# A graph layer with gathered rows: masks made for two groups at once, gathers dealt anew, a ring of 20

## The diff under test

Masks of an even group and the one after it are made by one VectorE instruction, which waits for the four gathers of both; mask buffers go from 4 to 6 and `eq` buffers from 6 to 8. The groups are dealt anew over the six stages. The ring has 20 row slots instead of 12, and the scratch for dynamic DMA descriptors is set to 4096.

```diff
-R = 12
+R = 20
...
-MB = 4
-EB = 6
+MB = 6
+EB = 8
...
-GATHERS = [50, 52, 76, 78, 78, 64]
+GATHERS = [64, 54, 71, 72, 72, 65]
...
-            def make_mask(g):
+            def make_masks(g):
                 s = G * g % R
-                for t in range(G):
+                for t in range(2 * G):
                     v.wait_ge(gathered[s + t], 16 * (G * g // R + 1))
                 if g >= MB:
-                    v.wait_ge(group_summed, g - MB + 1)
-                v.wait_ge(eq_ready, g + 1)
-                nc.vector.tensor_tensor(mask[:, g % MB, :, :, :],
-                                        eq[:, g % EB, :, None, :].to_broadcast([P, G, MIX, W]),
-                                        ring[:, s:s + G, D:D + MIX][:, :, :, None].to_broadcast([P, G, MIX, W]),
-                                        ALU.mult).then_inc(masks_ready, 1)
+                    v.wait_ge(group_summed, g - MB + 2)
+                v.wait_ge(eq_ready, g + 2)
+                nc.vector.tensor_tensor(mask[:, g % MB:g % MB + 2, :, :, :].rearrange("p g t m w -> p (g t) m w"),
+                                        eq[:, g % EB:g % EB + 2, :, :].rearrange("p g t w -> p (g t) w")[:, :, None, :]
+                                        .to_broadcast([P, 2 * G, MIX, W]),
+                                        ring[:, s:s + 2 * G, D:D + MIX][:, :, :, None]
+                                        .to_broadcast([P, 2 * G, MIX, W]),
+                                        ALU.mult).then_inc(masks_ready, 2)
...
             def prepare_gathers(slot):
                 for g in slot.gathers:
                     starts_g[g] = column(regs_g[g % 8], base_g[:, g:g + 1], N - D0)
-                    if g % 2 == 1 and g + 1 < NG:
-                        make_eq(g + 1)
-                    make_mask(g)
+                    if g % 2 == 0:
+                        make_masks(g)
+                        if g + 2 < NG:
+                            make_eq(g + 2)
...
-    nc = _bacc.Bacc("TRN2", target_bir_lowering=False, num_devices=1)
+    nc = _bacc.Bacc("TRN2", target_bir_lowering=False, num_devices=1, dynamic_dma_scratch_size=4096)
```

## The program it belongs to

```python
h = relu(layernorm(x))
H = gelu(h @ W1.T + b1)
X_src = H[src]
W_tar = gelu(X_src @ WA.T) @ WB.T                      # 4 per edge
agg = segment_sum(X_src[:, :, None] * W_tar[:, None, :], dst, num_segments=6250)
agg = gelu(agg)
out_edge = einsum('ehm,em->eh', agg[dst], W_tar)
agg_node = segment_sum(out_edge, dst, num_segments=6250) / maximum(cnt, 1)[:, None]
out = x + gelu(concatenate([agg_node, H], axis=1)) @ W2.T + b2
```

## Where the time went without the edit

| what | before |
|---|---|
| median of 3 runs, us | 1237.03 (1231.8 to 1238.61) |
| profiled execution, time / span, us | 1235.48 / 1233.7 |
| TensorE busy | 1053.0 us (85%) |
| VectorE busy | 901.9 us (73%) |
| GpSimd busy | 851.9 us (69%) |
| ScalarE busy | 634.3 us (51%) |
| mean granted clock of TensorE | 0.896 |

### Profiler output for the unedited kernel

One profiled execution on the slowest core, in us unless ns is written; L12 is line 12 of the kernel. 1 busy time (PEld: TensorE's weight loads), 2 busy tenths in 40 slices (PEclk: granted clock), 3 DMA queues, 4 the chain that ended last, 5 costly groups with the idle time before them and its releaser, 6 DMA issues.

```text
span 1233.7 us, 26415 instructions
## 1 busy us (share of the span) xinstructions
PE 1053.0 (85%) x7416; PEld 743.9 (60%) x7416; DVE 901.9 (73%) x2876; ACT 634.3 (51%) x1498; POOL 851.9 (69%) x910
## 2 busy tenths in 40 slices
PE   4957776658999998999799899889899989779987
PEld 3744333337778766677576676667676765446644
DVE  8648998884888687898487888668788866263275
ACT  6977766535455465676276667456566540000033
POOL 5437775555777777777777777777777777767445
PEclk9975666668999999999899999989899999889979
DMA  6335554447777755565655556555555667866632
GB/s 217 127 118 177 182 176 158 154 141 218 203 204 213 203 160 155 155 171 166 177 161 160 162 153 169 160 157 165 145 161 161 163 195 213 189 184 186 196 25 88
DMA packets 100422, 205.73 MB, mean 167 GB/s; under 512 B 29570, under 2 KB 48336, under 8 KB 99611
## 3 DMA queue, kind: packets, MB, share of 16 engines
q1 hardware_dynamic: 74804, 146.92, 40.0%
q0 software_dynamic: 25472, 57.11, 18.8%
HBM read 171.73 MB, written 32.22 MB: 165 GB/s over the span
## 4 chain that ended last, share of the span: by engine, by line
PE 42%; DVE 16%; POOL 13%; issue 12%; DMA 8%; ACT 5%; DVEq 3%; SPq 0%; ACTq 0%; POOLq 0%
PE ps L1581 20%; POOL q L780 13%; PE ps L1528 10%; PE ps L1547 7%; DMA q<-node_table,src_g 6%; DVE big L1338 3%; DVE big L1197 3%; PE ps L1531 2%; DVE q L1206 2%; DVE big L1184 2%; DVE mask L1172 2%; PE ps L1586 2%; DVEq L1154 2%; ACT big L823 1%; DMA out_dram<-q 1%
## 5 line engine op out<-in xcount | busy, mean ns | idle before, releaser
L780 POOL DMA_INDIRECT q<-node_table,src_g x796 | 780.5, 981 | 294.6 <-issue 214.4
L1581 PE MATMUL ps<-big,q 128*128 128x298 bf16 (+2 forms) x2940 | 528.9, 301 | 8.2 <-DMA q<-product_parts 7.6
L896 ACT ACTIVATE hot_b<-iota_b,q 128x128 bf16<-128x128 bf16 x848 | 270.0, 389 | 245.4 <-PE ps L1547 245.1
L1528 PE MATMUL ps<-mask,q 128*128 128x96 f32 x1592 | 275.2, 300 | 93.5 <-DVE mask L1172 90.3
L1581 PEld LDWEIGHTS ps<-big,q 128*128 128x128 bf16 x2940 | 267.9, 99 | 110.1 <-DMA q<-product_parts 7.7
L1528 PEld LDWEIGHTS ps<-mask,q 128*128 128x128 f32 x1592 | 236.3, 209 | 147.1 <-DVE mask L1172 133.4
L1206 DVE TENSOR_SCALAR q<-iota_a,q 128x294 bf16<-128x294 f16 (+2 forms) x848 | 238.1, 324 | 38.2 <-issue 22.8
L1547 PE MATMUL ps<-q,hot_b 128*128 128x294 bf16 (+2 forms) x848 | 211.2, 334 | 45.1 <-DVE big L1197 37.6
L1197 DVE TENSOR_TENSOR big<-big,ps 128x294 f32 (+2 forms) x411 | 225.9, 550 | 19.5 <-PE ps L1547 17.9
L1172 DVE TENSOR_TENSOR mask<-eq,q 128x192 f32<-128x192 bf16 x398 | 141.2, 356 | 121.6 <-DMA q<-node_table,src_g 106.0
L1184 DVE TENSOR_TENSOR big<-big,ps 128x120 f32 x398 | 110.1, 277 | 81.1 <-DVE big L1184 42.3
(11 more groups left out here) (145 smaller groups left out, 658.9 us busy)
## 6 DMA issues: line engine op xcount, KB each, us to landing
q<-product_parts SPq DMA_DIRECT2D x245, 388.0 KB
product_parts<-big SPq DMA_DIRECT2D x24, 776.0 KB, 3.5
q<-node_table,src_g POOLq DMA_INDIRECT x796
node_table<-big SPq DMA_DIRECT2D x12, 280.0 KB, 3.1
big<-node_table SPq DMA_DIRECT2D x24, 140.0 KB, 2.2
own_part<-big SPq DMA_DIRECT2D x12, 256.0 KB, 3.2
out_dram<-q SPq DMA_DIRECT2D x12, 256.0 KB, 2.0
big<-own_part SPq DMA_DIRECT2D x2, 1024.0 KB, 6.5
```

The costliest lines, as they stand in the source:

```text
L780: pool.indirect_dma_start(out=ring[:, t % R, :], out_offset=None, in_=table, in_offset=bass.IndirectOffsetOnAxis(ap=src_g[:, t:t + 1], axi ...
L896: last = nc.scalar.activation(hot_b[:, b % 2, i, :], iota_b[:, :], ACT.Abs, bias=nkey_b[:, t:t + 1])
L1528: nc.tensor.matmul(o[:, 0:MIX * W], ring[:, s + t, 0:D], mask[:, b, t, :, :], start=(t == 0), stop=(t == G - 1))
L1581: last = nc.tensor.matmul(ps[:, 3 + m, 0:n], cb[:, LEAD + P * (MIX * part + m):LEAD + P * (MIX * part + m + 1)], counts[k % 2][:, a, c0:c1 ...
```

## Forecast, written ahead of the run

GpSimd's row gathers were taken as the bound: 652 left at 1.26 us need about 820 us, ending near 1110 us, or 1122 with about 12 us given back. The kernel ends about 33 us earlier: 1204 us, from 1186 to 1228.

## Measured

The kernel now needs 2.5% less time.

| what | before | after |
|---|---|---|
| median, us | 1235.13 (4 runs, 1231.8 to 1238.61) | 1204.98 (4 runs, 1201.55 to 1206.71) |
| ratio of after to before | | 0.9752, 95% interval 0.9715 to 0.979 |
| profiled execution, time / span, us | 1235.48 / 1233.7 | 1201.55 / 1199.8 |
| TensorE busy, us | 1053.0 | 1040.4 |
| VectorE busy, us | 901.9 | 874.9 |

The kernel became about 30 us faster. The granted clock did not move with it. The trace of the kernel after, gathers' line over the whole span, answers to the earlier trace rows: durations in ns (shortest, median, longest), first and last start, then the idle time before them by what ended it.

The account below looks back on a forecast made before the run.

Parts of the forecast that it names:

- The gathers set the pace of the dense stages: Dense stages: GpSimd's row gathers go out without a break at about 1.26 us apiece, with TensorE 91% busy.
- About 144 gathers would be out at 288 us, 30 more than before: Stretch before the dense stages: at about 1.42 us each, GpSimd issues some 144 gathers by 288 us, 30 more.
- The first stretch would grow by 7 us: Stretch before the dense stages, limited by VectorE: 14 more groups, less the saving on masks, make it 7 us longer.
- VectorE's 10 us for 14 groups: First stretch: 14 more groups cost VectorE about 10 us in masks, additions and half a comparison each.
- some 4 us for cheaper masks: First stretch: a pair mask of about 570 ns against two times 356 saves 140 ns a pair, some 4 us.
- The remaining 652 gathers would need some 820 us: After the first stretch: 652 gathers left instead of 682, at 1.26 us about 820 us instead of 876.
- 12 us would be given back: Dense stages: about 12 us lost again to TensorE with next to no slack and pair masks awaiting four landed tiles.
- The tail behind the last gather would stay at some 78 us: End of the kernel: some 78 us follow the issue of the last gather.
- 1122 had been foretold: End of the gathers: near 1110 us by their pace, near 1122 us after giving back about 12 us.
- The gain would be about 33 us: Whole kernel: it ends about 33 us earlier, with gathers ending near 1122 us.
- Pair masks save VectorE time: VectorE's masks: one of 384 columns takes about 570 ns against two times 356, saving 140 ns a pair.
- It ends slower if the first stretch grows by its groups, some 55 us: Rival: first stretch grows 3.9 us for each of 14 groups, pairs' waits eat most saving; about 1250 us; slower 0.10.

## Looking back

### Why the prediction was right, and where a step of it missed

The main cause of the measured outcome is the new deal of the gathers: alone, with the ring of 12 and single masks, it took the kernel from 1233.02 to 1210.52 us. The gathers on GpSimd set the end, at 1.28 us each, and the deal moves some of them into a stretch in which GpSimd used to stand still for lack of free ring slots: alone it put 142 gathers ahead of the dense stages instead of 114 and cut the waits for slots there from 40.0 to 6.7 us. The larger ring adds 11 us when it comes without the deal and 13 to 15 us on top of it. The pair masks take back 7 to 9 us.

The prediction said 1204 us, and the kernel took 1204.98 us. That it fits to 1 us is partly luck, as the steps show. Its steps:

- *The gathers set the pace of the dense stages.* Right. Behind the first dense product a gather takes 1.28 us of the span before and after, and in all the kernels here the span ends 79 to 86 us after the last gather is issued. The ring of 20 without the other changes, which takes no work from any engine, ended the gathers 16 us and the kernel 11 us earlier.
- *About 144 gathers would be out at 288 us, 30 more than before.* The kind was right, the size low: 150 were out at 290.87 us, 36 more. The prediction counted them by their pace. The slots give the count more simply: 14 more groups free 28 more slots, and the ring has 8 more. A gather there took 1072 ns and not 1121, and there was hardly a wait for slots, 0.6 us.
- *The first stretch would grow by 7 us.* It grew by 9.6 us. Of VectorE's 10 us for 14 groups, the prediction had set off some 4 us for cheaper masks. Those 4 us never came: with single masks the first dense product was at 290.55 us, with pairs at 290.87. The mask itself came out as priced, 558 ns against some 570 ns foretold, though its price had been read off two different operations, the mask and the addition.
- *The remaining 652 gathers would need some 820 us, and 12 us would be given back because TensorE has no slack and pairs wait for four tiles.* 646 gathers were left and took 828 us. The size of the 12 us was right, the reasons are not what the traces show: 1.26 us was the pace from 410 to 1000 us, and over the whole of the dense stages it was 1.28 us already before, which alone makes 13 us. It stayed 1.28 us after. What the pairs cost there, the larger ring gave back.
- *The tail behind the last gather would stay at some 78 us.* It grew from 79.3 to 82.3 us (from the last issue to the end of the span). The gathers ended near 1119 us where 1122 had been foretold, and the longer tail took that gain back.
- *The gain would be about 33 us.* It was 30.2 us by the medians of four runs each. The prediction started from the median of three runs before, 1237.03 us, and with the fourth that became 1235.13 us. So part of the fit at 1204 us is the starting point.
- *Pair masks save VectorE time.* This is the step that missed in its effect. They do save it: 27 us less busy time over the kernel. But they make it slower. The cleanest case, both kernels timed side by side, is the ring of 20 with the old deal: 1224.92 us single against 1231.76 in pairs, and no run of one overlaps the other. In two more settings the times come from different sets: 1197.33 single against 1204.98 in pairs with the ring of 20 and the new deal, 1210.52 against 1219.68 with the ring of 12 and the new deal (there the pairs also have the scratch at 4096). The traces agree in all three: with pairs the last gather is issued 6.3, 5.6 and 9.3 us later. VectorE's busy time was not what bound the dense stages, so nothing came of saving it.
- *It ends slower if the first stretch grows by its groups, some 55 us.* It did not; 14 groups cost it 9.6 us, 0.7 us each and not 3.9, about what they take of VectorE's time. In the trace the chain ahead of the first dense product runs from VectorE's last piece of the split node table over the load of it (5.0 us).

How the pairs cost is only partly seen. GpSimd's gathers were busy for longer with pairs in all three settings, by 7.1 us (old deal, ring of 20), 2.3 us (new deal, ring of 20) and 4.3 us (new deal, ring of 12). Its waits for slots grew in the last two, by 4.6 and 4.9 us, and shrank by 1.3 us in the first. Together that is 5.8, 6.9 and 9.2 us, near the delays of the last gather. So slots that come free later are a part of it in two settings, and longer gathers a part in all three. Behind the first dense product a gather took 968, 970 and 967 ns in the mean with pairs, 957, 962 and 960 with single masks. Why is open. Making the even group's single mask wait for all four tiles left the last gather at 1112.0 us, where it was 1111.9 without that wait, so the wait for four tiles does not delay the gathers; its effect on the time, 1198.55 us in another set, cannot be told from the noise. What stays as candidates, not tried one by one: a gather is issued beside a VectorE instruction of 558 ns instead of 356, TensorE can start the even group only after that instruction, the comparison now stands behind the mask in VectorE's order, and the buffers are handled in pairs.

The fixed size of the descriptor scratch was not tried alone. The median gather was 944 ns with it and without it.

### What to carry to other kernels

When one engine issues at a steady pace and everything behind it follows, look for the stretch in which that engine waits, and deal it more work there: here one list of six numbers was worth 22.5 us of 1233. How many transfers that stretch can take is counted from the slots: those that its work frees, and those of the ring. A deeper ring helps in the same way, here by 11 us for 8 more slots. Merging instructions on an engine that does not set the pace saves its busy time and may still cost the kernel time, here 7 to 9 us; time it by itself before keeping it.

### What the runs showed of the hardware that was not expected

A gather of 128 rows of 560 bytes was issued in 944 ns (median) plus 0.30 us in every kernel here, whatever the ring and the scratch; in the first stretch, where VectorE is busy 81 to 83% of the time, its mean rose to between 1072 and 1121 ns, against 957 to 970 ns behind it. The Trainium skill, "SBUF — State Buffer", section "SBUF: two separate sides", says that GpSimd and some VectorE instructions shut each other out of a shared pair of ports, and that descriptor writing waits meanwhile. The longer gathers of the first stretch, and those of the kernels with pair masks, agree with that, but no run here separates it from other causes.
